# Values turned by VectorE in 32x32 blocks and carried across partitions by transfers within SBUF

## The edit

ScalarE's lift, TensorE's four transposes and VectorE's copy go for each of the 32 groups of values. In their place the VectorE waits for the projection and, still in tick 1 or 3, after the rotation of the tick's third unit, turns the 32x32 blocks of the bank: one 128x512 transpose into a staging buffer (straight, slot 1), and four 32x128 ones that write the diagonal blocks, which stay within their 32 partitions, straight into v_tok. The other twelve block places cross partitions: SyncE starts twelve transfers from SBUF to SBUF, each of 32 partitions x 4 tiles x 32 numbers, that is 16 KB in runs of 128 bytes. Attention waits for the transfers (v_moved), and the bank of the values is free when the VectorE has turned it (v_turned). The transfers stand on the same queue as the loads of weights, which keep their order. The whole diff:

```diff
--- before
+++ after
@@ -26,6 +26,8 @@
 GT = GROUP // P
 GB = GROUP // S
 BLOCK = 32
+QUADS = P // BLOCK
+MOVED = QUADS * (QUADS - 1) * 16
 PAIRS = H // KVH // 2
 TICKS = PAIRS * GROUPS
 EXPERTS, RANK, TOP_K, ROUTER = 64, 8, 16, 16
@@ -181,9 +183,8 @@
         cos_done = sem("cos_done")
         sin_done = sem("sin_done")
         rope_done = sem("rope_done")
-        v_lifted = sem("v_lifted")
         v_turned = sem("v_turned")
-        v_copied = sem("v_copied")
+        v_moved = sem("v_moved")
         scores_done = sem("scores_done")
         masked_done = sem("masked_done")
         max_done = sem("max_done")
@@ -219,6 +220,7 @@
         soft_v = soft[:, :, :].rearrange("p b k -> p (b k)")
         soft_blocks = soft_v.rearrange("p (t b k j) -> p t b k j", t=GT, b=2, k=2)
         prob_blocks = prob_t[:, :].rearrange("p (t q i) -> p t q i", t=GT, q=4)
+        turned_v = straight[:, 1, :]
         k_rot_v, prob_t_v = k_rot[:, :], prob_t[:, :]
         v_tok_v = v_tok[:, :, :].rearrange("p t d -> p (t d)")
         straight_v = straight[:, :, :].rearrange("p s n -> p (s n)")
@@ -283,6 +285,16 @@
         def x_cols(j, t):
             return slice((j % 2) * GROUP + t * P, (j % 2) * GROUP + (t + 1) * P)
 
+        def from_quad(q, k):
+
+            return turned_v.rearrange("p (t k i) -> p t k i", t=GT, k=QUADS)[q * BLOCK:(q + 1) * BLOCK, :, k, :]
+
+        def value_block(g, k, q):
+            return v_tok[k * BLOCK:(k + 1) * BLOCK, g * GT:(g + 1) * GT, q * BLOCK:(q + 1) * BLOCK]
+
+        def own_block(flat_tile, q):
+            return flat_tile.rearrange("p (t k i) -> p t k i", t=GT, k=QUADS)[q * BLOCK:(q + 1) * BLOCK, :, q, :]
+
         def turns(half, s, closing):
 
             return (2 * half + int(closing)) * TICKS + s + 1
@@ -312,6 +324,13 @@
             def load_wkv(g):
                 sp.dma_start(raw[:, 0, :], wkv[bass.ds(g * P, P), :]).then_inc(wkv_landed, 16)
 
+            def move_values(it, g):
+                sp.wait_ge(v_turned, it * GROUPS + g + 1)
+                for q in range(QUADS):
+                    for k in range(QUADS):
+                        if k != q:
+                            sp.dma_start(value_block(g, k, q), from_quad(q, k)).then_inc(v_moved, 16)
+
             def iteration(it, g_next, restart=False):
                 if restart:
 
@@ -322,10 +341,12 @@
                 load_wkv(g_next)
                 sp.wait_ge(wo_lo_ready[1], it + 1)
                 load_wq(0, g_next)
+                move_values(it, 1)
                 sp.wait_ge(wkv_lo_ready, it + 2)
                 load_wo(0, g_next)
                 sp.wait_ge(wq_lo_ready[0], it + 2)
                 load_wo(1, g_next)
+                move_values(it + 1, 0)
 
             def closing_iteration(it, h):
                 ending = h == HALVES
@@ -384,6 +408,7 @@
             sp.wait_ge(trig_turned, GROUPS)
             for part in range(GROUPS, HALVES * GROUPS):
                 load_mask(part)
+            move_values(0, 0)
             sp.wait_ge(bias_ready, HALVES * GROUPS)
             load_wo(0, 0)
             sp.wait_ge(piece_lo_ready, 3)
@@ -564,13 +589,11 @@
             def staging_free(u, it, opening):
 
                 name, back = before(u, 2, opening)
-                _, r, g = place(name, opening and not back)
+                if name[0] == "V":
+                    name, back = before(u, 4, opening)
                 if opening and back:
                     return
-                if r is None:
-                    act.wait_ge(v_turned, (it - back) * GROUPS + g + 1)
-                else:
-                    act.wait_ge(rope_done, (it - back) * ROT + r + 1)
+                act.wait_ge(rope_done, (it - back) * ROT + place(name, opening and not back)[1] + 1)
 
             def swap(name, it, opening=False):
                 u, r, _ = place(name, opening)
@@ -579,12 +602,6 @@
                 ps = proj_ps[u % BANKS]
                 nc.scalar.copy(swapped[0:D // 2, u % 2, :], ps[D // 2:D, :])
                 nc.scalar.copy(swapped[D // 2:D, u % 2, :], ps[0:D // 2, :]).then_inc(swap_done, 1)
-
-            def lift_values(name, it, opening=False):
-                u, _, _ = place(name, opening)
-                act.wait_ge(proj_done, it * PROJ + (u + 1))
-                staging_free(u, it, opening)
-                nc.scalar.copy(swapped[:, u % 2, :], proj_ps[u % BANKS][:, :]).then_inc(v_lifted, 1)
 
             def copy_route(k):
                 act.wait_ge(route_done, k + 1)
@@ -661,8 +678,6 @@
                     if tables is not None or start:
                         turned_hi(turning[0], turning[1])
                         turned_hi(turning[0], turning[1] + 1)
-                    if pair == 1 and not last:
-                        lift_values(units[3], owner)
                     if closing and s == 3:
                         piece_part(h, 2)
                         piece_part(h, 3)
@@ -697,7 +712,6 @@
             swap("Q0a", 0, opening=True)
             swap("Q0b", 0, opening=True)
             fill_tables(0, 1)
-            lift_values("V0", 0, opening=True)
             for half in range(HALVES):
                 iteration(half, half * KVH, first=True)
                 with act.Fori(1, LAST) as g:
@@ -817,10 +831,18 @@
                 if last == 16:
                     done.then_inc(probs_copied, 1)
 
-            def keep_values(it, g):
-                dve.wait_ge(v_turned, it * GROUPS + g + 1)
-                nc.vector.tensor_copy(v_tok[:, g * GT:(g + 1) * GT, :].rearrange("p t d -> p (t d)"),
-                                      soft_ps[:, :]).then_inc(v_copied, 1)
+            def turn_values(name, it, opening=False):
+                u, _, g = place(name, opening)
+                dve.wait_ge(proj_done, it * PROJ + (u + 1))
+                if not opening:
+
+                    dve.wait_ge(v_moved, (it * GROUPS + g) * MOVED)
+                    dve.wait_ge(attn_done, it * TICKS + (g * PAIRS - 2))
+                ps = proj_ps[u % BANKS][:, :]
+                nc.vector.transpose(turned_v, ps)
+                for q in range(QUADS):
+                    done = nc.vector.transpose(value_block(g, q, q), own_block(ps, q))
+                done.then_inc(v_turned, 1)
 
             def add_output(half, it, g, t):
                 m = it * GROUPS + g
@@ -876,6 +898,9 @@
 
             def gate_bottleneck(i):
                 dve.wait_ge(z_done, i + 1)
+                if i == 1:
+
+                    dve.wait_ge(v_moved, NIT * GROUPS * MOVED)
                 if i >= 2:
                     dve.wait_ge(z_turned, i - 1)
                 nc.vector.tensor_tensor(z_gate[:, i % 2, :].rearrange("p (e r) -> p e r", r=RANK),
@@ -934,8 +959,6 @@
                     dve.wait_ge(inv_done, tick0 + (s + 1))
                     nc.vector.tensor_tensor(soft[:, :, :], soft[:, :, :], per_row(row_inv[:, :], S),
                                             ALU.mult).then_inc(probs_done, 1)
-                    if pair == 0:
-                        keep_values(it, g)
                     if start and s == 0:
                         normalise(1, 2)
                         normalise(1, 3)
@@ -968,6 +991,7 @@
                     if pair == 1 and not last:
                         times_cos(units[2], owner)
                         add_rotated(units[2], owner)
+                        turn_values(units[3], owner)
                     if outputs:
                         add_output(done_half, done_it, done_g, 2)
                         if tables:
@@ -1029,6 +1053,8 @@
             add_rotated("Q0b", 0, opening=True)
             normalise(1, 0)
             normalise(1, 1)
+            dve.wait_ge(wq_lo_ready[1], 1)
+            turn_values("V0", 0, opening=True)
             make_bias(1)
             dve.wait_ge(bias_ready, GROUPS)
             dve.wait_ge(trig_ready, 4)
@@ -1125,7 +1151,7 @@
                     return
                 _, r, g = place(name, opening and not back)
                 if r is None:
-                    pe.wait_ge(v_lifted, (it - back) * GROUPS + g + 1)
+                    pe.wait_ge(v_turned, (it - back) * GROUPS + g + 1)
                 else:
                     pe.wait_ge(rope_done, (it - back) * ROT + r + 1)
 
@@ -1162,15 +1188,6 @@
                     (wq_hi[:, pair, c, d], wq_lo[:, pair, c, d], x_hi[:, c, cols], x_lo[:, c, cols])
                     for c in range(EC)]).then_inc(proj_done, 1)
 
-            def turn_values(it, g):
-                u, _, _ = place(f"V{g}")
-                pe.wait_ge(v_lifted, it * GROUPS + g + 1)
-                pe.wait_ge(masked_done, it * TICKS + (g * PAIRS + 1))
-                for t in range(GT):
-                    last = nc.tensor.transpose(soft_ps[:, t * D:(t + 1) * D],
-                                               swapped[:, u % 2, t * P:(t + 1) * P], eye[:, :])
-                last.then_inc(v_turned, 1)
-
             def project_output(it, g, t, pairs, whole, opening=False):
 
```

(8 more changed lines are left out.)

## What the kernel has to compute

```python
# x, ctx: (32, 64, 512); 32 query heads, 8 key/value heads, D = 128
q = rotate(layernorm(x) @ Wq)            # 32 heads
k = rotate(ctx @ Wk); v = ctx @ Wv       # 8 heads, each used by 4 query heads
p = softmax(mask(q @ k.T / sqrt(D)))     # 64 x 64 for each sequence and head
x = x + tanh(g_xattn) * ((p @ v) @ Wo)
x = x + tanh(g_ffn) * experts(x)         # 64 experts of rank 8, top 16 by a router
```

## Where the time went without the edit

| what | value |
|---|---|
| time, median of 3 | 1208.05 us (1207.73 to 1208.27) |
| the profiled execution: its time, its span | 1208.35 us, 1206.5 us |
| TensorE busy | 1185.5 us (98%) |
| VectorE busy | 985.6 us (82%) |
| ScalarE, GpSimd busy | 455.3 us (38%), 470.2 us (39%) |
| chain that ended last | PE 96%, DVE 2%, DMA 1% |
| v_tok copies on VectorE | 21.9 us, x32, 683 ns each |
| transfers | 60.70 MB in 19355 packets, 2544 of them under 512 B |
| granted TensorE clock | full in all 40 slices |

### One profiled run, no edit

How to read it: one execution, slowest core, us unless ns; L and a number is a source line. 1 busy time by engine, 2 the same in 40 slices (tenths; PEclk the granted TensorE clock), 3 DMA queues, 4 the chain that set the end, 5 groups by cost and what they waited for, 6 DMA issues and landing times.

```text
span 1206.5 us, 21905 instructions
## 1 busy us (share of the span) xinstructions
PE 1185.5 (98%) x7792; PEld 968.9 (80%) x7792; DVE 985.6 (82%) x2097; ACT 455.3 (38%) x719; POOL 470.2 (39%) x278
## 2 busy tenths in 40 slices
PE   5999999999999999999999999999999999999998
PEld 4788888888888888888888888888888888888887
DVE  7868888888888998767768898889888888676654
ACT  4543324343433434345433434332434343431110
POOL 5552425353333434365443444242535343520000
PEclk9999999999999999999999999999999999999999
DMA  7410202011111101032110101010100101100001
GB/s 247 157 69 3 71 17 70 17 35 52 35 52 35 52 17 56 32 105 71 36 53 36 53 17 70 0 70 18 70 17 35 52 35 52 45 18 18 36 35 53
DMA packets 19355, 60.70 MB, mean 50 GB/s; under 512 B 2544, under 2 KB 2672, under 8 KB 19184
## 3 DMA queue, kind: packets, MB, share of 16 engines
q1 hardware_dynamic: 18080, 57.43, 13.5%
q0 software_dynamic: 768, 2.10, 0.6%
q10 hardware_dynamic: 464, 0.60, 0.1%
HBM read 55.92 MB, written 4.19 MB: 50 GB/s over the span
## 4 chain that ended last, share of the span: by engine, by line
PE 96%; DVE 2%; DMA 1%; issue 0%; ACT 0%; POOL 0%; SPq 0%; DVEq 0%; ACTq 0%
PE proj_ps L1091 17%; PE proj_ps L1093 16%; PE proj_ps L1092 16%; PE y_ps L1091 11%; PE y_ps L1092 11%; PE y_ps L1093 11%; PE soft_ps L1283 6%; PE attn_ps L1354 6%; PE soft_ps L1170 1%; PE attn_ps L1107 1%; PE soft_ps L1233 1%; PE soft_ps L1326 1%; DMA resid<-x_dram 1%; DVE norm L764 0%; PE proj_ps L1211 0%
## 5 line engine op out<-in xcount | busy, mean ns | idle before, releaser
L444 POOL TENSOR_TENSOR swapped<-swapped,sin_t 128x512 f32<-128x512 f32 x160 | 236.5, 1479 | 576.8 <-ACT swapped L581 575.1
L814 DVE STREAM_TRANSPOSE prob_t<-soft 32x128 f32<-32x128 f32 x768 | 232.0, 302 | 10.6
L1091 PE MATMUL proj_ps<-x_hi,wq_hi 128*128 128x512 f32 x512 | 210.6, 411 | 0.6 <-issue 0.3
L1091 PE MATMUL y_ps<-wo_hi,o_hi 128*128 128x512 f32 x512 | 203.2, 397 | 0.0
L1093 PE MATMUL proj_ps<-x_hi,wq_lo 128*128 128x512 f32 x512 | 200.9, 392 | 0.0
L1092 PE MATMUL proj_ps<-x_lo,wq_hi 128*128 128x512 f32 x512 | 199.7, 390 | 0.0
L1092 PE MATMUL y_ps<-wo_lo,o_hi 128*128 128x512 f32 x512 | 199.6, 390 | 0.0
L1093 PE MATMUL y_ps<-wo_hi,o_lo 128*128 128x512 f32 x512 | 199.4, 389 | 0.0
L675 ACT CAST o_hi<-attn_ps 128x512 fp32r<-128x512 f32 x128 | 68.7, 589 | 266.9 <-PE attn_ps L1354 266.9
L580 ACT COPY swapped<-proj_ps 64x512 f32<-64x512 f32 x160 | 93.3, 583 | 104.4 <-PE proj_ps L1093 104.0
L830 DVE SCALAR_TENSOR_TENSOR resid<-y_ps,gate_gain,resid 128x512 f32<-128x512 f32 x128 | 93.5, 747 | 35.0 <-PE y_ps L1093 34.3
(11 more groups left out here) (129 smaller groups left out, 1835.3 us busy)
## 6 DMA issues: line engine op xcount, KB each, us to landing
raw<-wo_dram SPq DMA_DIRECT2D x32, 512.0 KB, 3.3
raw<-wq_dram SPq DMA_DIRECT2D x30, 512.0 KB, 3.2
raw<-wkv_dram SPq DMA_DIRECT2D x15, 512.0 KB, 3.2
raw<-ctx_t_dram SPq DMA_DIRECT2D x8, 512.0 KB, 5.8
out_dram<-q_rot SPq DMA_DIRECT2D x16, 256.0 KB, 2.0
resid<-x_dram SPq DMA_DIRECT2D x4, 512.0 KB, 9.1
resid<-x_dram SPq DMA_DIRECT2D x1, 2048.0 KB, 7.8
raw<-a_t_dram SPq DMA_DIRECT2D x2, 512.0 KB, 4.3
```

Source lines behind the costliest of these rows:

```text
L444: nc.gpsimd.tensor_tensor(swapped[:, u % 2, :], swapped[:, u % 2, :], sin_t[:, g * GROUP:(g + 1) * GROUP], ALU.mult).then_inc(sin_done, 1)
L814: done = nc.vector.transpose(prob_blocks[k * BLOCK:(k + 1) * BLOCK, :, q, :], soft_blocks[q * BLOCK:(q + 1) * BLOCK, :, k // 2, k % 2, :])
L1091: nc.tensor.matmul(ps, l_hi, r_hi, start=begin and i == 0, stop=False)
```

## Forecast, written ahead of the run

TensorE, busy 98% of the span, was taken to bound the kernel. About 4 us from inner iterations plus 3.5 us from outer ones, less 2 us in the opening, made 5.5 us less: 1202.5 us, range 1195 to 1211.

## On the chip

Run time went up by 1.9%.

The changed kernel takes 1231.27 us (1230.03 to 1232.62, 4 runs) against 1207.95 us before: a ratio of 1.0193, 95% interval 1.0175 to 1.0211, or 23.3 us more. The profiled execution has a span of 1229.0 us, 22.5 us more than before.

What follows compares the result with a forecast made beforehand.

Steps and rivals of the forecast that it cites:

- TensorE saves 0.35 to 0.44 us a group: Around the next projection, removing four transposes in each of 32 groups saves this much, 11 to 14 us in all.
- The turning takes about 1.9 us: On VectorE, end of the odd tick: four 32x128 transposes at 1.26 us plus one 128x512 at 0.6 to 0.7 us.
- VectorE is 0.45 us late in the even tick: Inner iterations: the turning outlasts 1.45 us idle; less the copy, 0.15 us gained in each of 24 groups, about 4 us.
- The four outer iterations give 3.5 us: Outer iterations, where TensorE turns the probabilities and VectorE has room: 8 times 0.44 us gained.
- The opening takes 2 us back: Opening: VectorE's 1.9 us and the first transfers stand ahead of the first attention, costing 2 us.
- Transfers stay hidden: Twelve issues at 0.46 us plus landing make 8 to 9 us; attention comes some 14 us after the turning.
- The named way to the slow side: Transfers need 15 us instead of 9; TensorE waits about 1 us in 32 groups, about 1225 us; slower overall 0.18.
- A turning of 2.4 us would only wipe out the inner gain: Inner iterations: a turning of 2.4 instead of 1.9 us would cancel only their gain of about 4 us.

## Looking back

### Why the prediction was wrong

The prediction was 1202.5 us, range 1195 to 1211, faster; measured were 1231.3 us, 1.9% slower.

The main cause is a change of order between two instructions, one of VectorE and one of GpSimd, that hold each other up; it is called the flip below. The turning of the values makes VectorE late by about half a microsecond in every even tick. GpSimd's product of the rotated half with the sines, which used to start 0.07 us after VectorE's scaling of the probabilities, now starts 0.12 us ahead of it, and the scaling takes 1.71 us instead of 0.69. Both come after ScalarE's exponential, so lateness alone would move both alike; but ScalarE used to wait 0.22 us for a projection ahead of the copies that release GpSimd, and when the exponential is late that wait is gone. In the inner iterations (12 of the 16) this chain on VectorE ends in the add of outputs that TensorE waits for, so 1.02 us goes straight to the time, 24 times: 24.5 us. Against this stands the 3.5 us that the inner iterations would have gained. With GpSimd made to wait for the scaling and nothing else changed, the changed kernel took 1205.8 us, 25.4 us less and 0.2% below the kernel before. With no change to the values at all, 1.8 us of dummy transposes in each group at the same place of the old kernel turned the same order and cost 30.5 us, where 1.3 us of them cost nothing.

Point by point:

- TensorE saves 0.35 to 0.44 us a group: right. With its four transposes gone, the start of the next projection moved from 0.58 to 0.23 us after the last matmul, and TensorE's busy time fell by 9.5 us.
- The turning takes about 1.9 us: right. From the start of the 128x512 transpose to the start of the softmax it was 1.91 us (298.51 to 300.42).
- VectorE is 0.45 us late in the even tick (every second stretch of work, the one after the turning), so the inner iterations give only 0.15 us a group: this is the step that failed. They took 0.88 us more a group, 21.2 us in all. The lateness was right, about half a microsecond, but the sum treated lateness as something that adds only its own length. It looked at how long VectorE's instructions take and not at what other engine starts beside them, though the old trace has GpSimd 0.07 us behind the scaling, already slowed from 1.29 to 1.77 us. Without the flip the sum holds: with GpSimd held back, an inner iteration took 65.13 us against 65.42 us, 0.15 us a group and 3.5 us in all, where 4 us was forecast.
- The four outer iterations give 3.5 us: too much. For the three that can be told from the opening the sum has 2.6 us. They gave 1.8 us, and 1.7 us with GpSimd held back, so the flip costs nothing there, where TensorE turns the probabilities. With two of the four diagonal transposes left out they gave 2.8 us: it is VectorE's turning that takes the rest; which wait it lengthens was not looked into.
- The opening takes 2 us back: too little. With the first outer iteration, which by the sum gives 0.9 us, the start of the kernel should take 1.1 us more; it took 3.0 us more. Of these, 1.6 us is TensorE waiting for the first transfers.
- Transfers stay hidden: right apart from the opening. Twelve issues took 7.67 us (0.64 us each, not 0.46). A landing, put at 2 to 3 us, took 1.8 us in the kernel with one transfer of the twelve. By these two the last has landed 9.5 us after the turning (the terms of the prediction add up to 7.5 to 8.5 us, not 8 to 9), and attention came 14.8 us after it.
- The named way to the slow side, transfers that need 15 us, gave a time near the measured one (1225 us) for a cause that is not at work: with eleven of the twelve transfers gone the kernel was no faster, at 1235.4 us, and the scaling just as slow.
- A turning of 2.4 us would only wipe out the inner gain: by the prediction's own sum this is wrong. Half a microsecond more in each of 24 groups is 12 us, which gives 1214.5 us and not about 1206, past the upper end of the range. The turning came out at 1.91 us, so this did not come into play.

Even with the order restored the gain is small, because VectorE, and not TensorE, sets the pace of the inner iterations. When instead two of the four diagonal transposes were left out, so that the order was right and VectorE had 0.6 us less to do a group, VectorE again waited for the scores, TensorE no longer waited for the adds of outputs, and the kernel took 1192.4 us.

The Trainium skill, SBUF — State Buffer, section "Who interferes with whom", says that issue order and not the shape of the operations decides who blocks. By that rule the sum gets a further term as soon as the order turns, and the traces agree: whichever started second was the long one, GpSimd with 1.77 us before and VectorE with 1.71 us, 1.02 us more than alone, after.

### What to carry to other kernels

Before work is added to an engine, look in the timeline for the instructions with two SBUF operands that run beside GpSimd's, and read who starts first and by how much; a margin of 0.07 us is no margin. Then follow both back to what they have in common, and ask which wait on the way keeps them in order. If the chain that bounds the kernel goes through VectorE, try a wait that makes GpSimd second: here, with GpSimd less than 40% busy, it cost nothing in the old kernel (1209.1 against 1208.5 us) and was worth 25 us in the changed one. VectorE's idle time here could be filled nearly to its length for nothing, and the next half microsecond of work cost 1.27 us a group.

### What the runs showed of the hardware

- VectorE's product of two SBUF operands (128x512, float32, 0.69 us alone) and GpSimd's (1.29 us alone) held each other up: started 0.12 us behind GpSimd's, VectorE's took 1.71 us; started 0.07 us behind VectorE's, GpSimd's took 1.77 us.
- Less than 0.3 us of lateness was enough to turn the order, and cost 1.27 us a group: 1208.8 us with 1.27 us of extra VectorE work a group, 1239.3 us with about 1.8 us.
- The two engines' order also decided an instruction with a single SBUF operand: the two mask instructions (int32 to bf16, 128x512) together took 4.91 us when they started behind GpSimd's two float32 subtractions (128x1024) and 0.75 us when they started ahead of them.
- One issue of a 16 KB transfer within SBUF took 0.60 us of SyncE's queue (median), more than the 0.33 us of a 512 KB load of weights in the same kernel.
- Block transposes on VectorE do not all cost by their size: six of 128x128 from SBUF to contiguous columns took 1.27 us, four of 32x128 from PSUM to strided columns 1.25 us.
